# A gated delta-rule block on one Trainium2 core: clipping and decay masking moved from GpSimd to VectorE, and a ratio kept in SBUF instead of PSUM

## The edit

1. Mix phase: the three clips of a unit go from GpSimd to VectorE, ahead of the backward scans.
2. Mix phase: the bound, the inverse and the ratio are computed in place in the SBUF tile `both`, one instruction of 128x1024 where there were two of 128x512 in PSUM.
3. Mix phase: VectorE bounds a unit's denominators before it finishes the ratio of the unit before, not behind it; the forward scans wait for an earlier unit's last read of the tile.
4. Attention phase: GpSimd's masking of the gate sums is gone. VectorE computes gate sum minus the column's own sum plus the mask in eight instructions at slots 8 and 9, and ScalarE takes the exponential of 128x512 without a bias, two instructions in place of eight. The negated gate sums (line 1000) are gone.

```diff
-        ratio = [gates[4:6], gates[6:8]]
# GpSimd, mix phase
-            def clips(s):
-                ...
-                g.tensor_scalar(clip[:, s % 2, 0, :], tokens(later, s), 30.0, None, ALU.min)
-                g.tensor_scalar(clip[:, s % 2, 1, :], tokens(later, s), vecs[:, 2, k:k + 1], 30.0, ALU.add, ALU.min)
-                g.tensor_scalar(clip[:, s % 2, 2, :], tokens(later, s), vecs[:, 3, k:k + 1], 30.0, ALU.add, ALU.min).then_inc(clip_ready, 1)
-            clips(0)
             for i in range(-2, NS + 2):
-                if i + 3 < NS:
-                    clips(i + 3)
# ScalarE, mix phase
             def inverses(s):
+                den = both[:, s % 3, :, 1, :]
                 act.wait_ge(den_ready, s + 1)
-                for r in ratio[s % 2]:
-                    a.activation(r[:, :], r[:, :], ACT.Ln)
+                a.activation(den, den, ACT.Ln)
                 act.drain()
-                for r in ratio[s % 2]:
-                    ins = a.activation(r[:, :], r[:, :], ACT.Exp, scale=-1.0)
-                ins.then_inc(inverse_ready, 1)
+                a.activation(den, den, ACT.Exp, scale=-1.0).then_inc(inverse_ready, 1)
# VectorE, mix phase
+            def clips(s):
+                ...
+                v.tensor_scalar(clip[:, s % 2, 0, :], tokens(later, s), 30.0, None, ALU.min)
+                v.tensor_scalar(clip[:, s % 2, 1, :], tokens(later, s), vecs[:, 2, k:k + 1], 30.0, ALU.add, ALU.min)
+                v.tensor_scalar(clip[:, s % 2, 2, :], tokens(later, s), vecs[:, 3, k:k + 1], 30.0, ALU.add, ALU.min).then_inc(clip_ready, 1)
             def forward(s):
                 dve.wait_ge(scaled_ready, s + 1)
+                if s >= 3:
+                    dve.wait_ge(later_ready, s - 2)
             def guard(s):
-                dve.drain()
+                den = both[:, s % 3, :, 1, :]
                 dve.wait_ge(sums_ready, s + 1)
-                if s >= 2:
-                    dve.wait_ge(later_ready, s - 1)
-                for i in range(2):
-                    ins = v.tensor_scalar(ratio[s % 2][i][:, :], both[:, s % 3, i, 1, :], 1e-8, None, ALU.max)
-                ins.then_inc(den_ready, 1)
+                v.tensor_scalar(den, den, 1e-8, None, ALU.max).then_inc(den_ready, 1)
             def finish(s):
+                num = both[:, s % 3, :, 0, :]
                 dve.wait_ge(inverse_ready, s + 1)
-                for i in range(2):
-                    r = ratio[s % 2][i][:, :]
-                    ins = v.tensor_tensor(r, both[:, s % 3, i, 0, :], r, ALU.mult)
-                ins.then_inc(ratio_ready, 1)
+                v.tensor_tensor(num, num, both[:, s % 3, :, 1, :], ALU.mult).then_inc(ratio_ready, 1)
                 dve.drain()
-                ins = v.scalar_tensor_tensor(out=tokens(mixed, s), in0=ratio[s % 2][0][:, :], scalar=scale[:, b:b + 1],
+                ins = v.scalar_tensor_tensor(out=tokens(mixed, s), in0=both[:, s % 3, 0, 0, :], scalar=scale[:, b:b + 1],
                                              in1=tokens(mixed, s), op0=ALU.mult, op1=ALU.mult)
             for i in range(-2, NS + 2):
+                if 0 < i + 2 < NS:
+                    clips(i + 2)
                 if 0 <= i + 1 < NS:
                     backward(i + 1)
                 if 0 <= i < NS:
                     forward(i)
+                if 0 <= i - 1 < NS:
+                    guard(i - 1)
                 if i - 2 >= 0:
                     finish(i - 2)
-                if 0 <= i - 1 < NS:
-                    guard(i - 1)
# attention phase: ScalarE
             def exp_decay(l):
-                W("gneg_ready", l + 1)
-                if l > 0:
-                    W("attn_ready", 2 * l)
+                W("e_ready", l + 1)
                 for h in range(HPG):
-                    W("masked", 2 * l + h + 1)
-                    for ch in range(NCH):
-                        ins = a(decay[:, h, ch, :], gb[:, h, sl(ch, CH)], ACT.Exp, bias=sm["gneg"][:, ch, h:h + 1])
-                    ins.then_inc(S["decay_ready"], 1)
+                    a(decay[:, h, :, :], decay[:, h, :, :], ACT.Exp).then_inc(S["decay_ready"], 1)
# attention phase: VectorE
+            def log_decay(m, hs):
+                if hs[0] == 0:
+                    W("gb_in", HPG * 16 * m + HPG * 16)
+                for h in hs:
+                    for ch in range(NCH):
+                        ins = v.scalar_tensor_tensor(out=decay[:, h, ch, :], in0=gb[:, h, sl(ch, CH)], scalar=sm["gct"][:, ch, h:h + 1],
+                                                     in1=t["causal"][:, :], op0=ALU.subtract, op1=ALU.add)
+                if hs[-1] == HPG - 1:
+                    ins.then_inc(S["e_ready"], 1)
                         elif k == 8:
                             conv_tap("qk", l, 1, 3)
+                            log_decay(l, [0])
+                        elif k == 9:
+                            log_decay(l, [1])
# attention phase: GpSimd
-            def mask_gates(l):
-                pool.wait_ge(S["gb_in"], l * (16 * HPG) + 16 * HPG)
-                for h in range(HPG):
-                    x = gb[:, h, :].rearrange("p (c s) -> p c s", s=CH)
-                    g.tensor_tensor(x, x, t["causal"][:, :].unsqueeze(1).to_broadcast([P, NCH, CH]), ALU.add).then_inc(S["masked"], 1)
```

More of the change, by code:

```diff
@@ L183, in _ @@
             g.tensor_copy(t["identr"][:, :], ident[:, :]).then_inc(consts, 1)
-            def clips(s):
[L187 to L191, removed]
-                if s >= 2:
-                    pool.wait_ge(expo_ready, s - 1)
-                g.tensor_scalar(clip[:, s % 2, 0, :], tokens(later, s), 30.0, None, ALU.min)
-                g.tensor_scalar(clip[:, s % 2, 1, :], tokens(later, s), vecs[:, 2, k:k + 1], 30.0, ALU.add, ALU.min)
-                g.tensor_scalar(clip[:, s % 2, 2, :], tokens(later, s), vecs[:, 3, k:k + 1], 30.0, ALU.add, ALU.min).then_inc(clip_ready, 1)
             def products(s):
@@ L254, in inverses @@
             def inverses(s):
+                den = both[:, s % 3, :, 1, :]
                 act.wait_ge(den_ready, s + 1)
-                for r in ratio[s % 2]:
-                    a.activation(r[:, :], r[:, :], ACT.Ln)
+                a.activation(den, den, ACT.Ln)
                 act.drain()
-                for r in ratio[s % 2]:
-                    ins = a.activation(r[:, :], r[:, :], ACT.Exp, scale=-1.0)
-                ins.then_inc(inverse_ready, 1)
+                a.activation(den, den, ACT.Exp, scale=-1.0).then_inc(inverse_ready, 1)
             def keep_later(s):
                 act.wait_ge(ratio_ready, s + 1)
-                a.activation(tokens(later, s), ratio[s % 2][1][:, :], ACT.Copy, scale=scale[:, unit(s)[1]:unit(s)[1] + 1]).then_inc(later_ready, 1)
+                a.activation(tokens(later, s), both[:, s % 3, 1, 0, :], ACT.Copy, scale=scale[:, unit(s)[1]:unit(s)[1] + 1]).then_inc(later_ready, 1)
             def high_half(b):
@@ L318, in _ @@
             v = nc.vector
+            def clips(s):
+                k, b = unit(s)
+                if k == 0:
+                    dve.wait_ge(side_loaded[b], 16)
+                if s >= 2:
+                    dve.wait_ge(expo_ready, s - 1)
+                v.tensor_scalar(clip[:, s % 2, 0, :], tokens(later, s), 30.0, None, ALU.min)
+                v.tensor_scalar(clip[:, s % 2, 1, :], tokens(later, s), vecs[:, 2, k:k + 1], 30.0, ALU.add, ALU.min)
+                v.tensor_scalar(clip[:, s % 2, 2, :], tokens(later, s), vecs[:, 3, k:k + 1], 30.0, ALU.add, ALU.min).then_inc(clip_ready, 1)
             def backward(s):
@@ L370, in _ @@
             v.tensor_reduce(csum[:, :], condb[:, :, :], AX.X, ALU.add).then_inc(csum_ready, 1)
+            clips(0)
             dve.wait_ge(tf_ready, 1)
@@ L497, in attention_phase @@
         sm = {n: sb(n, [P, NCH, HPG]) for n in
-              ("gct", "gneg", "bct", "edd", "cneg", "oss", "rarg", "rstd")}
+              ("gct", "bct", "edd", "cneg", "oss", "rarg", "rstd")}
         sm2 = [{n: sb(f"{n}{i}", [P, NCH, HPG]) for n in ("egp", "egn", "edec", "egl", "cpos")} for i in range(2)]
@@ L512, in attention_phase @@
                  "zeros_ready gathered block_in_loaded block_inverted block_stored inv16_loaded sq_ready sums_full sk_ready exps_ready irk_ready ktok_full ktok_ready kk_full kq_products_full vtok_full "
-                 "vtok_ready gneg_ready masked decay_ready b_ready lower_ready "
+                 "vtok_ready e_ready decay_ready b_ready lower_ready "
                  "kq_full w_ready oq_ready u_full u_ready os_full s_ready o_ready ss_ready rarg_ready "
@@ L999, in qk_columns @@
                 v.tensor_copy(sm["gct"][:, :, :], t["gcol"][:, sl(b, NCH), sl(g, HPG)])
-                v.tensor_scalar(sm["gneg"][:, :, :], t["gcol"][:, sl(b, NCH), sl(g, HPG)], -1.0, None, ALU.mult).then_inc(S["gneg_ready"], 1)
                 v.tensor_copy(sm["bct"][:, :, :], t["bcol"][:, sl(b, NCH), sl(g, HPG)])
@@ L1052, in small @@
                 W("sums_full", m + 1)
```

(3 more changed lines are left out.)

## The program it belongs to

```python
# cond, done for two sets (w, u); k = v = side input, r = x
decay = exp(-exp(w)) * (0.5 + 0.5 * tf)
ek = exp(minimum(k, 30.0));  ekv = ek * v
nf, df = forward_scan(ekv, ek, decay);  nb, db = backward_scan(ekv, ek, decay)
euk = exp(minimum(u + k, 30.0))
num = nf + nb - ekv + euk * v
den = df + db - ek + euk
out = sigmoid(r) * (num / maximum(den, 1e-8)) * (0.8 + 0.2 * tf)

# attention, per head and chunk; g is the running sum of the gates
decay = where(tril, exp(g[:, None] - g[None, :]), 0.0)
M = where(stril, (k_beta @ k.T) * decay, 0.0)
T = inverse(eye + M)
attn = (q @ k.T) * decay
```

## Where the time went without the edit

| what | number |
|---|---|
| median of three runs | 3786.01 us |
| the profiled execution: time, span | 3785.71 us, 3783.8 us |
| TensorE, VectorE, ScalarE, GpSimd busy | 88%, 65%, 52%, 40% of the span |
| granted TensorE clock, mean | 0.982 |
| 50 to 200 us: TensorE, VectorE, ScalarE, GpSimd busy | 14.2, 132.8, 105.2, 145.6 us of 150 us |
| 400 to 500 us: the same | 97.3, 65.0, 54.5, 37.4 us of 100 us |
| first unit's forward scans end | 41.8 us |
| last unit's forward scans end | 253.1 us |
| last ratio of the mix phase stored (line 364) | 269.7 us |
| 1000 to 1500 us: TensorE idle, waiting for ScalarE's slot copies (line 937) | 7.3 us in 10 waits |
| 1000 to 1500 us: ScalarE's eight exponentials (line 896) in one iteration, from 1011.06 us | 2.45 us |
| the same iteration: ScalarE's slot copies after them begin; TensorE's next product begins | 1013.62 us; 1014.24 us |
| the same iteration: VectorE's line 1090 ends and line 1106 begins; TensorE's product that needs line 1106 begins | 1015.69 us and 1015.62 us; 1016.36 us |
| GpSimd in units of the mix phase: lines 194, 195, 196 (clips), one each | 1.50, 2.00, 1.99 us |
| VectorE in the mix phase: line 350 (bound), line 364, one each | 0.69, 0.75 us |

### One profiled run, no edit

The page is one execution under the profiler, slowest core; times in us unless marked ns, Lnnn a source line. Parts: engine busy times, 40 slices in busy tenths (PEclk is TensorE's granted clock), DMA queues, the critical chain, the costliest instruction groups (busy, mean ns, idle before and its releaser), DMA issues. The chain is left out here.

```text
span 3783.8 us, 58251 instructions
## 1 busy us (share of the span) xinstructions
PE 3344.6 (88%) x18978; PEld 2619.3 (69%) x18978; DVE 2453.1 (65%) x5143; ACT 1968.5 (52%) x4746; POOL 1505.5 (40%) x2617
## 2 busy tenths in 40 slices
PE   0114999999999999999999999999999999999987
PEld 0113777777777777777777777777777777777763
DVE  6873566666666666666676666666666666666643
ACT  5762555554555555555555555555555555555531
POOL 9963343433433343434344333434333433334310
PEclk9998999999999999999999999999999999999988
DMA  2013222222222222222222222222222122222202
GB/s 95 33 50 135 70 73 73 72 54 71 75 74 64 67 62 76 75 75 69 53 70 77 72 68 72 54 76 76 73 75 70 51 78 70 74 66 66 56 5 100
DMA packets 291213, 261.53 MB, mean 69 GB/s; under 512 B 220992, under 2 KB 249792, under 8 KB 281152
## 3 DMA queue, kind: packets, MB, share of 16 engines
q1 hardware_dynamic: 281696, 123.60, 13.5%
q10 hardware_dynamic: 9216, 134.22, 9.6%
HBM read 228.11 MB, written 29.62 MB: 68 GB/s over the span
## 5 line engine op out<-in xcount | busy, mean ns | idle before, releaser
L638 PE MATMUL x<-xs,w_high 128*128 128x512 f32 x3072 | 1063.4, 427 | 40.0 <-POOL w_low L1229 34.6
L638 PE MATMUL x<-xs,w_low 128*128 128x512 f32 x1536 | 613.6, 399 | 0.0
L873 ACT ACTIVATE uvec<-rb,cpos 128x128 f32<-128x128 f32 x512 | 160.1, 364 | 868.5 <-PE rb L658 868.5
L638 PEld LDWEIGHTS x<-xs,w_high 128*128 128x128 f32 x3072 | 531.3, 193 | 104.5 <-POOL w_low L1229 35.5
L937 ACT ACTIVATE slot<-lane 128x512 fp32r<-128x512 f32 x640 | 350.8, 608 | 402.1 <-PE lane L764 401.7
L1212 POOL TENSOR_TENSOR block_step<-block_in 64x14 f32<-64x14 f32 (+6 forms) x896 | 229.1, 256 | 506.3 <-DMA block_in<-blocks_dram 385.6
L1244 POOL TENSOR_TENSOR rstd<-rarg,powers 128x8 f32<-128x8 f32 x64 | 105.4, 1647 | 625.8 <-DVE rarg L1046 625.8
L638 PEld LDWEIGHTS x<-xs,w_low 128*128 128x128 f32 x1536 | 292.4, 190 | 67.8
L764 PEld LDWEIGHTS lane<-pinv,slot 128*128 128x128 f32 x1536 | 200.2, 192 | 190.2 <-ACT slot L937 98.9
L1009 DVE SCALAR_TENSOR_TENSOR cacc<-x,cwqk,cacc 128x511 f32<-128x511 f32 (+2 forms) x384 | 281.2, 746 | 44.3 <-ACT cacc L860 22.4
L1009 DVE SCALAR_TENSOR_TENSOR cacc<-x,cwv,cacc 128x511 f32<-128x511 f32 (+2 forms) x384 | 281.7, 747 | 37.9 <-ACT cacc L860 4.1
(11 more groups left out here) (203 smaller groups left out, 7737.2 us busy)
## 6 DMA issues: line engine op xcount, KB each, us to landing
xs<-mix_dram ACTq DMA_DIRECT2D x64, 2048.0 KB, 7.7
gb<-cum_dram SPq DMA_DIRECT2D x128, 256.0 KB, 4.4
w_in<-in_w_qkvz SPq DMA_DIRECT2D x48, 512.0 KB, 4.1
w_out<-in_w_out SPq DMA_DIRECT2D x16, 512.0 KB, 4.7
blocks_dram<-bt SPq DMA_DIRECT2D x512, 8.0 KB, 1.5
inverse_dram<-block_out SPq DMA_DIRECT2D x64, 128.0 KB, 2.2
inv<-inverse_dram SPq DMA_DIRECT2D x512, 16.0 KB, 1.8
side_kv<-in_side SPq DMA_DIRECT2D x4, 1024.0 KB, 11.5
```

The lines of the kernel that those rows point to most:

```text
L638: ins = mm(PROJ_BANK[kind][i][:, :], w, x, start=(k == 0 and j == 0), stop=(k == KC - 1 and j == 2))
L873: ins = a(uvec[:, h, :], rb[:, sl(h, HD)], ACT.Copy, scale=sm2[p]["cpos"][:, ch, h:h + 1])
```

## A guess before measuring

In the mix phase, where GpSimd had set the pace, VectorE would wait out most of GpSimd's two sums. Mix phase +45 us and attention about +3 us were given as 3832 us, range 3765 to 3862.

## On the chip

Run time went up by 1.2%.

The changed kernel takes 3836.84 us (median of five runs, 3827.82 to 3847.39), the kernel before beside it 3786.72 us (median of five, 3785.71 to 3805.18), 50.1 us less. The means of all executions on record, 22 of the changed kernel and these five of the kernel before, give a ratio of 1.0117 (95% interval 1.0097 to 1.0139): 1.2% slower. The ratios further down are of means too, and so can differ a little from those of the medians. The profiled execution of the changed kernel has a span of 3827.5 us, 43.7 us above the 3783.8 us of before.

A forecast was written before the change was run, and what follows sets the result against it.

The forecast's parts named there:

- VectorE would wait for GpSimd: Mix phase: bound, ratio, line 364 and clips, now reading SBUF alone, come exactly when GpSimd starts two 2.34 us sums.
- the meeting would fall on both sums: Mix phase: VectorE waits out most of both GpSimd sums, 4.7 us, making a unit 18 to 18.8 us.
- The sum: Whole kernel: mix phase +45 us and attention about +3 us, predicted 3832 us.
- The terms for VectorE's undisturbed unit: Mix phase: scans 9.7 us, bound 0.9, ratio 1.3, line 364 0.75, clips 1.3, given as about 14.2 us.
- The mix phase's terms: Fifteen units take about 270 us instead of 211; start gives back 8 us, tail 4 us: +45 us.
- an earlier start and a shorter tail: Mix phase: an earlier start gives back 8 us and a shorter tail 4 us.
- attention would gain little: Attention: ScalarE saves 1.3 us per iteration, but TensorE's next product needs VectorE's line 1090 directly, so little is gained.
- the +3 us: Attention: about +3 us in all; eight more VectorE instructions meet GpSimd's weight splits only in half the iterations.
- The other side: Mix phase: VectorE's short instructions run before the sums, unit 14.2 us, attention gains a little, 3760 us; faster 0.18.

The follow-up runs named there:

- the attention part alone: The kernel before with only the attention phase's part of the change, the mix phase left as before: 3788.86 us, ratio 1.0005.

## Review

### Why the prediction was right

The main cause of the 50 us (3836.84 us against 3786.72 us): VectorE's short instructions on SBUF operands met GpSimd's two sums in every unit of the mix phase, and the engines waited for each other instruction by instruction. In the changed kernel the ratio took 3.37 us and the product behind it 2.66 us; with the same instructions placed behind the backward scans they took 1.22 and 0.75 us, a unit fell from 18.04 to 13.87 us, and the kernel from 3836.8 to 3785.2 us.

- **That VectorE would wait for GpSimd** was read from two places of the trace before: an instruction with two SBUF inputs took 4.23 us and ended just behind a 4.50 us GpSimd instruction, and one of eight alike took 1351 ns instead of 346. It held: such instructions waited in the changed kernel, and with the ratio back in PSUM its two instructions took 1.28 us beside a running sum, as long as undisturbed. The Trainium skill, "SBUF — State Buffer", section "Who interferes with whom", says that a VectorE instruction with two SBUF inputs contends with a GpSimd instruction that reads SBUF, that one in a 2-port mode contends with GpSimd as well, and that one with at most one SBUF input outside those modes does not. The traces agree, with the 3.37 us in SBUF and the 1.28 us in PSUM.
- **That the meeting would fall on both sums** (4.7 us a unit, 18 to 18.8 us in all) was right in mechanism and a little large. Measured 4.06 us on ratio and product, 0.42 us more on a 128x4 product that the prediction did not count, and 18.04 us a unit. The bound (the lower limit put on the denominators) took 0.67 us where 0.9 was reckoned, and the clips 0.41 to 0.48 us: the bound got in ahead of the first sum, ratio and product then each waited behind one sum, and the clips came when both sums were done. The Trainium skill, "SBUF — State Buffer", section "SBUF: two separate sides", says that whoever starts first keeps the shared pair of ports for the whole instruction. The trace agrees: the ratio, issued at 103.96 us, ended about 1.1 us behind the first sum. It also shows that a second sum issued at 106.21 us did not get ahead of that ratio.
- **The sum** is loosely added, by amounts that are small beside the loss. The terms for VectorE's undisturbed unit (9.7, 0.9, 1.3, 0.75 and 1.3 us) make 13.95 us and not 14.2; with the short instructions out of the way a unit took 13.87 us. The mix phase's terms (270 less 211, less 8, less 4) make 47 us and not 45, and with 3 us for attention the time would be 3836 us and not 3832.
- **That an earlier start and a shorter tail would give some back** (8 and 4 us): the first forward scans started 6.3 us earlier, and from the last forward scans' start to the first projection passed 69.7 us instead of 73.4. The fifteen steps between them took 268.3 us instead of 211.2, predicted about 270. In sum the mix phase lost 47.1 us in the trace, predicted 45.
- **That attention would gain little** held. Whether the +3 us has the right sign can't be told: the traces have -3.4 us from the first projection to the end (at mean granted clocks of 0.982 before and 0.983 after), but the attention part alone gave 3788.86 us against 3788.03, a ratio of 1.0005 (0.9996 to 1.0014). That interval, -1.5 to +5.3 us, holds the +3 as well as no change at all. TensorE's wait for ScalarE's copies (44.7 us in 61 waits) went, and one for VectorE's addition to the inverse (61.1 us in 61 waits) came, since VectorE was already just in time for that product before. VectorE's eight new instructions, which subtract and mask the gate sums, did wait (mean 564 ns, longest 2461, median 346), in time that VectorE had to spare.
- **What the prediction left open** is which part of the change makes the meeting. Each part makes a smaller one alone, and only the two together the large one. Ratio back in PSUM, clips still on VectorE: 16.09 us a unit and 3816.9 us. The first clip then waits 1.2 us for the second sum; the bound as two instructions into PSUM costs 0.6 us more than as one in SBUF, and the 128x4 product still waits 0.4 us. Clips back on GpSimd, ratio still in SBUF: 15.54 us and 3801.7 us, since GpSimd then starts its sums later and VectorE's instructions meet a clip and short products. That the bound now comes ahead of the ratio was not tested alone; it did in both of these kernels. The clips' move freed GpSimd to start its sums the moment the forward scans end, and the ratio's move made VectorE's next instructions the kind that must wait.
- **The other side** named in the prediction, that VectorE's short instructions get in ahead of the sums (a unit of 14.2 us, 3760 us), did not come: only the bound got in. With the short instructions moved behind the backward scans the unit is that short (13.87 us), but the time is that of the kernel before, 3785.2 us: the first forward scans start at 36.4 us (37.0 before the change, 30.7 in the changed kernel) and the last at 255.4 us (248.3 before the change), since the last step to them takes 16.6 us where it took 8.4. With no backward scans left to run there, VectorE idles 4.75 us for the sums, and the bound then meets a 4.50 us GpSimd instruction and takes 4.97 us instead of 0.69.

### What to carry to other kernels

Before moving elementwise work from GpSimd to VectorE, or a scratch tile from PSUM to SBUF, look in the timeline at what GpSimd does in the very microseconds in which VectorE's all-SBUF instructions will run; durations summed per engine do not show it (14.2 us a unit by the sum, 18.04 us on the chip). A group whose mean is far above its median or its twin's can hold such waits counted as busy time; the timeline shows whether each ends just behind an instruction of the other engine. The cure can be order alone: put instructions with a PSUM operand beside GpSimd's work and the others where GpSimd idles; here that alone moved the first projection from 368.7 to 323.3 us and the median from 3836.8 to 3785.2 us.

### What the runs showed of the hardware that was not expected

- A tiny VectorE instruction can wait as long as a large one. A 128x4 product with both inputs in SBUF (0.16 us where nothing meets it) took 4.41 us beside a GpSimd instruction of 4.49 us, with the short instructions moved behind the backward scans, and 4.41 us beside one of 4.50 us in the kernel before.
- Turns are taken at the end of single instructions, even when the next one of the same engine is already issued: of GpSimd's two sums, issued back to back, the second let VectorE's ratio go first and so took 3.32 us instead of 2.34.
- Part of the scatter goes with the granted TensorE clock. In the profiled executions the stretch from the first projection to the end took 3458.8 us at a mean granted clock of 0.983 (the changed kernel), 3466.8 us at 0.981 (ratio in PSUM) and 3474.7 us at 0.976 (the attention part alone), with the same attention program.
